# One transformer layer on one core: new places for the first feed-forward weights, the turned x1 and the attention's DMAs

## The chip, the core and the metric

The kernel runs on one core of one Trainium2 chip. The metric is the device time of one execution in microseconds (us). TensorE is called PE, VectorE DVE, ScalarE ACT, GpSimd POOL and SyncE SP. In this kernel SP only issues DMAs.

## The reference

A post-norm layer on x of shape (4, 512, 512), in float32: attention with 32 query heads and 8 key/value heads of 16, with rotary embedding and a causal mask, then a feed-forward part of width 1792 whose weights are made from two arrays each.

```python
x = _layernorm(x + attn(x, Wq, Wk, Wv, Wo))
x = _layernorm(x + ffn(x, w1, mean_w1, w2, mean_w2, w3, mean_w3))
# in ffn, for each of the three pairs:
d = w - base
W = base + jnp.mean(jnp.abs(d)) * jnp.sign(d)
h = silu(x @ W1.T) * (x @ W3.T);  out = h @ W2.T
```

## The kernel before

Everything is written out by hand: for each engine a program of its own, and semaphores between them, so each engine's order is the order of the code. Large products are done as three products of a high and a low part (`three`, L1071 to L1073).

**Attention.** `sections` runs five sections, one for each batch b = 0 to 3 and a last one (b = 4) without scores of its own. A section has eight steps `st`, one for each key/value head g, and each step is a loop over 11 units n. In a step PE computes for head g the scores whose row minima are taken (`pass1`, L1170, minima on DVE, L900), for head g - 2 the scores again, with the maximum folded in (`pass2`, L1187 and the mask L1189), whose exponentials ACT takes (`exp_unit`, L672), and for heads g - 2 and g - 3 the products with V (`pv`, L1198). Into the units are put one tile of a projection (steps 0, 1, 2, 4, 5, 6), the output projection of the batch before (steps 4 to 7, L1071), and in the last section the transposes of x1 (`turn_x1`, L1120).

**Rotary tiles.** A projected tile is multiplied by DVE (L888 to L892), added on POOL (L529), and split into three bf16 parts: ACT writes part 0 (`high`, L660), POOL the rest (L533), ACT part 1 (`middle`, L664), POOL part 2 (`low`, L537). SP then stacks the parts into Qs with 3, 2 and 1 DMAs (`stack_q`, L386). All six count on one semaphore `q_in`, and `high` of the next tile waits for all six of the tile before. DVE's next product (L888) waits for `low`.

**Output of a head.** ACT copies it (`o_copy`, L679), SP writes it to `o_dram` (L458), and after every second head reads two pieces back, Oc (L468) and the sums den (L469). DVE takes the reciprocal (L1015), SP writes and spreads it (L454, L483), POOL multiplies (L576), ACT and POOL split the result (L722, L584). In SP's program the reads of Oc and den stand between the stacking of part 1 and that of part 2, behind a wait until the write to `o_dram` has landed.

**Mean of |w - base|.** 42 pieces of 512 KB of the weights (`load_co`, L379) are loaded by SP, two a step in steps 0 to 6 of sections 0 to 2, into two buffers; POOL takes the difference (`diff`, L546) and ACT the absolute sum (`abs_sum`, L683, in units 8 and 10). The two diffs stand on POOL's program on either side of the normalising (L576) and of `low`.

**Into the feed-forward part.** The weights of its first tile are loaded when section 4 begins (`load(0, 0)`, L371), differenced on POOL in step 0 (L513), given their sign on ACT in step 1 (`sign`, L619), and made in DVE in step 1 (`weights`, L771 to L776). Twelve tiles of x1 (batches 0 to 2) are transposed in steps 0 and 1, six in each, through PSUM banks 0 and 1; ACT writes each one's high part XH (`turned_high`, L652) and DVE its low part XL (`turned_low`, L855). Then `begin_ffn` on PE does three `gate_up` products of 24 matmuls each. The feed-forward part has 56 units of 36 matmuls.

## Time and profile before

| | us |
|---|---|
| median of 3 runs | 952.8 |
| lowest and highest of them | 952.06, 953.29 |
| the profiled execution, its own time | 955.65 |
| its span | 953.9 |

In the profile each engine's busy time stands beside its idle time and what ended that idle time. The step borders used below are the starts of the first `pass1` matmul of a step (from step 0 of the last section on, of its first exponential). Attention runs from about 34 us to 465 us, the feed-forward part from there to about 938 us.

### The profile page before, as it was taken

Reading aid. Unit: us, or ns where it says so; the run is one execution under the profiler, and the core shown is the slowest. Engines: PE = TensorE matmul, PEld = TensorE weight load, DVE = VectorE, ACT = ScalarE, POOL = GpSimd, SP = SyncE. Lnnn points to the kernel's source line nnn. Section 1 sums busy time; section 2 is a strip of 40 time slices with the busy share of each in tenths; the row PEclk is TensorE's granted clock in tenths of the full one; section 3 lists DMA queues with packets and bytes.
Section 4 is the critical chain, followed back from the end, with each engine's and each line's share of the span. In section 5 each row is a group of like instructions: output and inputs, shape, how many; then the busy total and the mean of one; then the engine's idle time right before and its main releaser. Section 6 shows DMA issues by size and latency. Waiting matters only on the chain.

```text
span 953.9 us, 15456 instructions
## 1 busy us (share of the span) xinstructions
PE 881.5 (92%) x5186; PEld 619.4 (65%) x5186; DVE 703.1 (74%) x1867; ACT 343.8 (36%) x677; POOL 275.4 (29%) x338
## 2 busy tenths in 40 slices
PE   4489899899989999999899999999999999999993
PEld 3245445455545555455687888888888888888882
DVE  8587758677766677676669877777787778777876
ACT  3247657555665555557611110111111111111114
POOL 2355536644466433312242011101101110110012
PEclk9689989999989999999999999999999999999997
DMA  6956787863675545413231011101110111010004
GB/s 207 152 154 180 193 211 203 195 156 96 200 176 153 141 88 134 95 46 108 74 126 67 25 42 67 67 0 66 66 66 0 66 66 46 20 66 0 1 1 176
DMA packets 49690, 95.26 MB, mean 100 GB/s; under 512 B 11424, under 2 KB 25760, under 8 KB 48608
## 3 DMA queue, kind: packets, MB, share of 16 engines
q1 hardware_dynamic: 49200, 94.13, 35.6%
q10 hardware_dynamic: 432, 0.39, 0.4%
q8 instruction: 32, 0.52, 0.2%
q14 instruction: 26, 0.21, 0.1%
HBM read 66.72 MB, written 14.02 MB: 85 GB/s over the span
## 4 chain that ended last, share of the span: by engine, by line
PE 74%; DVE 12%; DMA 5%; issue 3%; ACT 2%; POOL 1%; SPq 1%; ACTq 0%; POOLq 0%; DVEq 0%
PE PS L1071 19%; PE PS L1073 18%; PE PS L1072 18%; PE PS L1170 6%; PE PS L1198 5%; DVE masked L900 5%; PE PS L1187 5%; PE PS L1189 2%; DMA Qs<-parts 2%; DMA o_dram<-Oe 1%; DMA Qs<-masked 1%; DVE rp L892 1%; DVE y L799 1%; ACT y L630 1%; DVE bnst L926 1%
## 5 line engine op out<-in xcount | busy, mean ns | idle before, releaser
L900 DVE CUSTOM_DVE_ANT_0 masked<-PS,mkw 128x384 bf16<-128x384 f32 (+3 forms) x512 | 226.4, 486 | 97.5 <-PE PS L1170 96.3
L672 ACT ACTIVATE Pt<-PS 128x512 f32<-128x512 f32 (+1 forms) x352 | 188.9, 561 | 134.5 <-PE PS L1189 133.3
L1071 PE MATMUL PS<-XH,WH 128*128 128x512 f32 x448 | 174.5, 390 | 2.4 <-DVE XL L855 2.4
L1073 PE MATMUL PS<-XH,WL 128*128 128x512 f32 x448 | 174.3, 389 | 0.0
L1072 PE MATMUL PS<-XL,WH 128*128 128x512 f32 x448 | 174.3, 389 | 0.0
L624 ACT ACTIVATE sg<-PS 128x512 f32<-128x512 f32 x56 | 33.5, 599 | 366.6 <-PE PS L1073 366.6
L1170 PE MATMUL PS<-Ks,Qs 96*128 96x384 bf16 (+3 forms) x512 | 134.5, 316 | 33.3 <-DVE negM L900 18.5
L1187 PE MATMUL PS<-Qs,Ks 99*128 99x256 bf16 (+3 forms) x512 | 142.7, 312 | 9.1 <-ACT Pt L672 7.2
L513 POOL TENSOR_TENSOR Wr<-Wr 128x512 f32<-128x512 f32 x42 | 54.1, 1317 | 307.3 <-DMA Wr<-wall 307.3
L799 DVE TENSOR_TENSOR y<-PS,y 128x512 f32<-128x512 f32 x224 | 139.5, 682 | 0.0
L1170 PEld LDWEIGHTS PS<-Ks,Qs 96*128 96x128 bf16 x512 | 41.5, 100 | 104.4 <-DVE negM L900 54.7
L1189 PE MATMUL PS<-idb,mkw 128*128 128x128 bf16 x512 | 103.4, 227 | 0.0
L1071 PEld LDWEIGHTS PS<-XH,WH 128*128 128x128 f32 x448 | 84.1, 188 | 20.4 <-DVE XL L855 3.1
L1073 PEld LDWEIGHTS PS<-XH,WL 128*128 128x128 f32 x448 | 84.1, 188 | 17.6
L1072 PEld LDWEIGHTS PS<-XL,WH 128*128 128x128 f32 x448 | 84.1, 188 | 17.3
L1071 PE MATMUL PS<-WH,hH 128*128 128x512 f32 x224 | 87.6, 391 | 0.2 <-POOL hL L603 0.2
L1072 PE MATMUL PS<-WL,hH 128*128 128x512 f32 x224 | 87.2, 389 | 0.0
L1073 PE MATMUL PS<-WH,hL 128*128 128x512 f32 x224 | 87.2, 389 | 0.0
L1198 PE MATMUL PS<-Pt,V 128*32 128x512 f32 (+3 forms) x1024 | 87.2, 461 | 0.0
L788 DVE TENSOR_TENSOR hf<-PS,hb 128x512 f32<-128x512 f32 x53 | 36.7, 692 | 66.3 <-PE PS L1073 66.2
L1189 PEld LDWEIGHTS PS<-idb,mkw 128*128 128x128 bf16 x512 | 52.5, 103 | 25.0 <-issue 4.4
L546 POOL TENSOR_TENSOR y<-y 128x512 f32<-128x512 f32 x42 | 53.7, 1279 | 48.1 <-DMA y<-wall 48.0
(114 smaller groups left out, 1229.9 us busy)
## 6 DMA issues: line engine op xcount, KB each, us to landing
y<-wall SPq DMA_DIRECT2D x42, 512.0 KB, 6.1
Wr<-wall SPq DMA_DIRECT2D x42, 512.0 KB, 4.8
Qs<-parts SPq DMA_DIRECT2D x90, 128.0 KB, 4.0
o_dram<-Oe SPq DMA_DIRECT2D x32, 256.0 KB, 3.1
Oc<-o_dram SPq DMA_DIRECT2D x16, 256.0 KB
y<-x SPq DMA_DIRECT2D x4, 1024.0 KB, 6.5
Inv<-inv_dram SPq DMA_DIRECT2D x16, 256.0 KB
xraw<-xt SPq DMA_DIRECT2D x14, 256.0 KB, 4.8
```

The lines of the kernel that those rows point to most:

```text
L513: pool.tensor_tensor(w[:, 0], w[:, 0], w[:, 1], ALU.subtract).then_inc(w_diff, 1)
L546: pool.tensor_tensor(co[:, c % 2, 0], co[:, c % 2, 0], co[:, c % 2, 1], ALU.subtract).then_inc(co_diff, 1)
L672: act.activation(Pt[t][:, h:h + m, :], PS[:, BANKS_P2[(g[0] * NU + n) % 3], 0:m * w].rearrange("p (m w) -> p m w", m=m), ACT.Exp, scale=SC ...
L799: dve.tensor_tensor(yt, PS[:, BANK_Y + t, :], yt, ALU.add).then_inc(y_free, 1)
L900: least = dve.tensor_tensor_reduce(masked[:, (g[0] * NU + n) % 2, i * w:(i + 1) * w], bank, mkw[:, S - w:S], -1.0, -MASKED, ALU.add, ALU.m ...
L1071: pe.matmul(dst, stH, moH, start=(k == 0), stop=False)
L1072: pe.matmul(dst, stH, moL, start=False, stop=False)
L1073: return pe.matmul(dst, stL, moH, start=False, stop=(k == n - 1))
L1170: last = pe.matmul(bank[:, i * w:(i + 1) * w], Qs[0:ROWS, GH * g[1] + h0 + i, P * t:P * (t + 1)], Ks[0:ROWS, g[1], 0:w], start=True, stop= ...
L1187: pe.matmul(bank[:, i * w:(i + 1) * w], Ks[0:ROWS + 3, g[1], P * t:P * (t + 1)], Qs[0:ROWS + 3, GH * g[1] + h0 + i, P * t:S], start=True, ...
L1189: last = pe.matmul(bank[:, i * w:i * w + P], mk, idb[:], start=False, stop=True)
L1198: last = pe.matmul(PS[32 * h:32 * (h + 1), BANK_O, P * t:S], V[:, t, g[1], :], Pt[t][:, h, :], start=(t == 0), stop=(t == QT - 1), tile_po ...
```

## The change

SP's order is new. den is read directly from Oe, for each head, ahead of the write to `o_dram`; the read of Oc (`gather`) and the write of the reciprocals (`keep_inverse`) open the following step, so that nothing stands between the stacking of parts 1 and 2. `q_in` and `k_kept` have one semaphore for each part, and `high`, `middle` and `low` each wait for their own part only (`part_free`); `low` had no such wait. The weight pieces of the means are issued by ACT, one in unit 0 and one in unit 9 of a step, and are used in steps 1 to 7 in place of 0 to 6. Three of the four loads of x into y are issued by ACT in step 0 of sections 1 to 3. On POOL the normalising goes behind `low` and the second diff, except in step 4. The reciprocal on DVE is at unit 2 in place of 7.

In the last section the transposes are spread four to a step over steps 0 to 2, in banks 6 and 7, and DVE makes both parts of eight of the twelve. The first feed-forward weights are loaded in step 4 of section 3, differenced in step 6, signed in step 7, and made in steps 0 and 1 of section 4. The 24 matmuls of the first gate and up product go between the transposes of step 2. The two first `silu` stand at the heads of steps 3 and 4 on DVE, and both sigmoids at the head of step 3 on ACT.

```diff
-ADD_AT, STAT_AT, MAX_AT, DEN_AT = 1, 3, 3, 7
+ADD_AT, STAT_AT, MAX_AT, DEN_AT = 1, 3, 3, 2
+CO_LOAD = (0, 9)
+X_LOAD = (0, 6)
+FIRST_CO = (6, 10)
+WEIGHT_LOAD, WEIGHT_DIFF = 4, 6
+SIGN_AT = {(7, 2): 0, (7, 5): 1, (7, 8): 2}
+WEIGHT_AT = {(0, 0): 0, (0, 4): 1, (1, 0): 2}
+GATE_AT = (1, 2, 3, 5, 6, 7, 8, 9)
+TURN_AT_B = ((3, 5, 7, 9), (2, 4, 6, 8), (2, 4, 6, 8))
+VECTOR_TURNS = (1, 3, 4, 5, 6, 7, 9, 11)
...
@@ SP @@
-                            if sec.nxt and st < NCO // 2:
-                                load_co(b, 2 * st)
-                                load_co(b, 2 * st + 1)
...
+                            gather(sec.tile(st, 4))
+                            keep_inverse(sec.tile(st, 4))
...
+                                sp.dma_start(den[half:half + 64, :], Oe[HD:P:2 * HD, :].rearrange("h (c x) -> h c x", x=den.shape[1])
+                                             ).then_inc(den_in, 16)
                                 sp.dma_start(o_dram[g[1] // 2, GH * (g[1] % 2):GH * (g[1] % 2) + GH], Oe[:]
                                              ).then_inc(o_kept, 16)
                             if mine:
                                 stacks(tile, b + (who == "nxt"), r + b * N_ROPE, 1)
-                            t = sec.tile(st, 3)
-                            if t:
-                                hold(sp, o_kept, t[0] * 32 + 48, passed)
...
@@ POOL @@
+                            if t and st == OUT_STEP:
+                                normalise(t)
                             if mine:
+                                part_free(pool, ps, b, 2)
                                 low(r)
+                            if sec.nxt and st:
+                                diff(b, 2 * st - 1)
+                            if t and st != OUT_STEP:
+                                normalise(t)
...
@@ ACT @@
+                    def load_co(b, c):
+                        act.wait_ge(co_abs, b * NCO + c + 1)
+                        act.dma_start(co[:, c % 2], wall[b, c]).then_inc(co_in[c % 2], 16)
...
@@ DVE @@
+                        if n in VECTOR_TURNS:
+                            dve.wait_ge(t_done, n + 1)
+                            dve.tensor_copy(XH[:, n // KT, n % KT, :], PS[:, turn_bank(n), :]).then_inc(t_copied, 1)
+                            dve.wait_ge(t_copied, VECTOR_TURNS.index(n) + 1)
...
@@ PE @@
+                    def first_gate(i):
+                        t, k = i // KT, i % KT
+                        if i == 0:
+                            pe.wait_ge(t_out, KT)
+                            pe.wait_ge(h_out, 1)
+                        if k == 0:
+                            pe.wait_ge(w_out, t + 1)
```

On SP, in steps 2 and 3 of a middle section, before the change (L386 stacks parts, L434 writes the transposed maxima):

```order
L434 DMA Qs<-mT 3x16x128
L386 DMA Qs<-parts 16x8x512 x3
L458 DMA o_dram<-Oe 128x512
L386 DMA Qs<-parts 16x8x512 x2
L468 DMA Oc<-o_dram 128x1x512
L469 DMA den<-o_dram 128x1x32
L386 DMA Qs<-parts 16x8x512
L379 DMA y<-wall 128x1024 x2
L434 DMA Qs<-mT 3x16x128
```

The same place now (L413 stacks parts, L477 writes the maxima, L460 is the read of Oc):

```order
L477 DMA Qs<-mT 3x16x128
L413 DMA Qs<-parts 16x8x512 x3
L501 DMA den<-Oe 64x1x32
L503 DMA o_dram<-Oe 128x512
L413 DMA Qs<-parts 16x8x512 x3
L460 DMA Oc<-o_dram 128x1x512
L445 DMA inv_dram<-inv 128x32
L477 DMA Qs<-mT 3x16x128
```

The last stacking DMA has moved ahead of the read of Oc, and the two weight loads have left the queue.

On ACT, steps 1 and 2 of a middle section before (L683 is the absolute sum, L672 an exponential):

```order
L672 ACTIVATE Pt<-PS 128x512
L683 ACTIVATE y,asum<-y 128x512
L672 ACTIVATE Pt<-PS 128x512 x2
L683 ACTIVATE y,asum<-y 128x512
L672 ACTIVATE Pt<-PS 128x512 x4
L660 ACTIVATE parts<-rp 128x512
L672 ACTIVATE Pt<-PS 128x384 x3
```

And now (L723 is the absolute sum, L710 an exponential, L728 a weight load):

```order
L710 ACTIVATE Pt<-PS 128x512
L723 ACTIVATE y,asum<-y 128x512
L710 ACTIVATE Pt<-PS 128x512
L728 DMA y<-wall 128x1024
L710 ACTIVATE Pt<-PS 128x512
L723 ACTIVATE y,asum<-y 128x512
L710 ACTIVATE Pt<-PS 128x512
L728 DMA y<-wall 128x1024
L710 ACTIVATE Pt<-PS 128x512 x3
L698 ACTIVATE parts<-rp 128x512
```

Two DMA issues now stand between the exponentials.

On PE, the passage from attention to the feed-forward part before (L1120 is a transpose of x1, L1071 to L1073 the gate product):

```order
L1120 MATMUL PS<-idf,y 128x128 x4
L1198 MATMUL PS<-Pt,V 32x512 x4
L1198 MATMUL PS<-Pt,V 32x384 x4
L1198 MATMUL PS<-Pt,V 32x256 x4
L1198 MATMUL PS<-Pt,V 32x128 x4
L1071 MATMUL PS<-XH,WH 128x512
L1072 MATMUL PS<-XL,WH 128x512
L1073 MATMUL PS<-XH,WL 128x512
```

And now (L1175 is the transpose):

```order
L1265 MATMUL PS<-Pt,V 32x512 x4
L1265 MATMUL PS<-Pt,V 32x384 x4
L1265 MATMUL PS<-Pt,V 32x256 x4
L1265 MATMUL PS<-Pt,V 32x128 x4
L1126 MATMUL PS<-XH,WH 128x512
L1127 MATMUL PS<-XL,WH 128x512
L1128 MATMUL PS<-XH,WL 128x512
L1175 MATMUL PS<-idf,y 128x128 x4
L1126 MATMUL PS<-XH,WH 128x512
```

Four of the twelve transposes now stand behind the last products with V, between the matmuls of the first gate product.

## Rows read from the trace of the kernel before

**Rows 1.** The page: PE's busy time and its share of the span

```profile
PE 881.5 (92%) x5186; PEld 619.4 (65%) x5186; DVE 703.1 (74%) x1867; ACT 343.8 (36%) x677; POOL 275.4 (29%) x338
```

**Rows 2.** Busy time by stretch: steps of attention, last one of the feed-forward part

```profile
core 0: us, PE busy (x) PEld busy (x) DVE busy (x) ACT busy (x) POOL busy (x), PEclk, DMA share, GB/s
...
137.50:153.04 15.54, 13.47 (x101) 7.12 (x98) 9.10 (x36) 10.12 (x23) 10.34 (x15) 0.89 0.51 165
...
248.21:259.79 11.58, 11.58 (x102) 6.70 (x98) 8.92 (x36) 8.32 (x19) 7.14 (x13) 1.00 0.59 191
...
164.71:178.61 13.90, 10.99 (x90) 5.23 (x86) 8.79 (x36) 8.66 (x19) 10.21 (x12) 0.88 0.80 173
271.47:287.95 16.48, 12.51 (x90) 5.94 (x86) 8.95 (x36) 8.86 (x19) 10.39 (x13) 0.79 0.80 177
380.83:393.77 12.94, 10.99 (x90) 5.23 (x86) 8.10 (x35) 7.42 (x15) 5.89 (x10) 0.87 0.57 109
67.51:77.40 9.89, 9.40 (x89) 4.62 (x86) 8.20 (x35) 7.51 (x17) 8.87 (x10) 1.00 0.65 162
112.48:126.39 13.91, 11.41 (x85) 5.62 (x81) 10.24 (x39) 8.33 (x17) 6.84 (x10) 0.75 0.62 162
222.68:237.10 14.42, 12.94 (x94) 7.01 (x94) 11.92 (x45) 8.76 (x16) 5.99 (x9) 0.88 0.32 68
443.02:453.24 10.22, 9.56 (x92) 5.94 (x91) 4.28 (x8) 9.22 (x20) 4.22 (x4) 1.00 0.58 208
453.24:465.63 12.39, 9.47 (x103) 5.84 (x101) 8.66 (x15) 11.23 (x23) 3.33 (x3) 1.00 0.18 62
...
540.00:560.00 20.00, 20.00 (x90) 16.58 (x89) 13.72 (x24) 1.71 (x3) 3.80 (x3) 1.00 0.23 80
```

**Rows 3.** Timeline of SP's DMA issues around step 3 of section 2

```profile
267.29 0.60 SPq L458 DMA_DIRECT2D o_dram<-Oe  x1
268.05 1.19 SPq L386 DMA_DIRECT2D Qs<-parts  x2
272.14 0.67 SPq L468 DMA_DIRECT2D Oc<-o_dram  x1
272.85 0.63 SPq L469 DMA_DIRECT2D den<-o_dram  x1
273.53 0.61 SPq L386 DMA_DIRECT2D Qs<-parts  x1
```

**Rows 4.** Timeline of ACT in that step (in brackets: idle before it, and releaser)

```profile
279.50 0.63 ACT L660 ACTIVATE parts<-rp 128x512 bf16<-128x512 f32 x1 [3.58 <-DMA Qs<-parts]
```

**Rows 5.** Timeline of POOL, steps 7 of section 0 and 1 of section 1

```profile
109.87 1.27 POOL L546 TENSOR_TENSOR y<-y 128x512 f32<-128x512 f32 x1 [3.11 <-DMA y<-wall]
...
138.07 1.26 POOL L546 TENSOR_TENSOR y<-y 128x512 f32<-128x512 f32 x1 [10.82 <-DMA y<-wall]
```

**Rows 6.** Timeline of SP's DMA issues, sections 0 and 1

```profile
31.90 13.88 SPq L379 DMA_DIRECT2D y<-wall  x4
...
127.55 0.59 SPq L475 DMA_DIRECT2D y<-x  x1
...
129.54 0.98 SPq L379 DMA_DIRECT2D y<-wall  x2
```

**Rows 7.** The tile y: landing times of its DMAs

```profile
DMA to landing us min/median/max: 2.5/5.9/10.8
```

**Rows 8.** Timeline of ACT: three DMAs that ACT issues at the start

```profile
23.86 2.02 ACTq L751 DMA_DIRECT2D Qs<-masked  x3
```

**Rows 9.** Timeline of PE where the feed-forward part begins

```profile
445.80 0.66 PE L1120 MATMUL PS<-idf,y 128*128 128x128 f32 x4 [0.15 <-DVE few L864]
...
465.63 0.50 PE L1071 MATMUL PS<-XH,WH 128*128 128x512 f32 x1 [0.91 <-DVE XL L855]
```

**Rows 10.** Timeline of DVE: a copy out of PSUM, and what a reciprocal waited for

```profile
43.43 0.69 DVE L1030 COPY vT<-PS 128x512 f32<-128x512 f32 x1
...
471.75 0.35 DVE L1015 RECIPROCAL inv<-den 128x32 f32<-128x32 f32 x1 [3.23 <-DMA den<-o_dram]
```

224 lines of the change are left out of this document (128 added, 96 removed).

## The prediction

> **What bounds the kernel now.** I read the page first. PE is busy 92% of the span [rows 1], and the feed-forward part leaves nothing to win: a stretch of 20 us there is PE from end to end, 90 matmuls, 0.22 us each [rows 2]. So the question is only where PE stands still during attention, and the share of a whole run does not say that. I therefore cut attention into its steps and asked for the busy time of each [rows 2]. What to look at is the length of steps that do the same work. Step 1 takes 11.58 us in section 2, all of it PE, but 15.54 us in section 1. Step 3 has no projection, and takes 9.89 us in section 0, yet 13.90, 16.48 and 12.94 us in sections 1, 2 and 3. Step 7 of section 0, without a projection and without an output projection, takes 13.91 us. In every long one the granted clock is also below 1, between 0.75 and 0.89: PE idled, and for some microseconds after that it was granted the lower level (1.2 GHz in place of 2.4), so that a stall costs more than its gap. The lengths of the steps hold both, so I count in lengths.
>
> Then I asked what ended the waits in those steps.
>
> **Step 3.** SP issues the write of a head's output at 267.29 and two stacking DMAs at 268.05. Then it stands until 272.14, since the read of Oc waits until that write has landed, and only behind it, at 273.53, does the last stacking DMA of the tile go out [rows 3]. ACT's `high` of the next tile wants all six DMAs of the tile before, and so sits idle for 3.58 us until 279.50 [rows 4]. The exponentials stand behind it on ACT, and PE's second pass behind those. The same order stands in sections 1 and 3.
>
> **Step 1 of section 1.** POOL's diff waits 10.82 us, until 138.07, for a weight piece [rows 5]. That piece was issued at 129.54, behind 1 MB of x at 127.55 on the same queue [rows 6]. The absolute sum and the exponentials of ACT wait behind it.
>
> **Step 7 of section 0.** A diff waits 3.11 us for its piece [rows 5], and behind it on POOL stand the normalising and `low`, for which DVE's next rotary product waits.
>
> **The change, part by part.** The sum is made against the profiled execution: span 953.9, own time 955.65 us. The median of the runs is 952.8, that is 2.85 us less, and I subtract the same sum from it.
>
> 1. *SP's order and the split semaphores (step 3).* The last stacking DMA now follows `low` directly, some 4 us earlier, and `high` needs only the three DMAs of part 0, which went out before 267.29, when today's wait ends at 279.50. Twelve microseconds are more than the longest landing in [rows 7]. This wait goes whole. What is late next? PE alone would take 9.4 to 9.9 us, as in section 0. POOL is busy 10.2 to 10.4 us in step 3 of sections 1 and 2 [rows 2]: two splits of x, three operations of the tile, two diffs, one split of the output. So I take 11.0 us there, and 10.3 in section 3, where POOL has 5.9 and no diffs: 2.9 + 5.5 + 2.6 = 11.0 us. The ends are 9.9 in each (13.6 us won) and half of my figure (5.5).
>
> 2. *Weight pieces away from x's loads (step 1 of section 1).* x's loads now come one at a time, in unit 6 of step 0, behind the two pieces that step 1 needs. Section 2 shows the step without the wait: 15.54 - 11.58 = 4.0 us.
>
> 3. *POOL's order (step 7 of section 0).* `low` no longer stands behind the normalising (1.3 us), and the piece has been issued in the step before. But step 7 now also has two diffs and two absolute sums that it had not. I take 11.5 us in place of 13.9: 2.4 us. The ends: 9.9 us for the step (4.0 won), and nothing won.
>
> 4. *The end of attention.* In steps 0 and 1 of the last section ACT is the full engine: 9.22 of 10.22 and 11.23 of 12.39 us, while PE is busy 9.56 and 9.47 [rows 2]. PE idles there for 3.6 us, the last 0.91 of them just before the first gate product at 465.63 [rows 9]. The change takes eight copies of XH and three signs off ACT in this stretch, and puts the copies on DVE at about 0.69 us each, the copy out of PSUM in [rows 10]: 5.5 us more for DVE, which is busy 12.9 of 22.6 us now and so can hold them. Four transposes go to step 2 and cost PE the same there. The 24 matmuls of the first product are the same work in another place, between transposes, where each round trip through DVE is covered by a product. So the gain is at most about what PE idles now: 3.6 us, and somewhat more, since busy times of overlapping matmuls hide small gaps. I take 3.0. The ends are 1 and 5 us. The cover that this needs is that the weights are made in time: three times DVE operations of about 2 us in units 0, 4 and 0, ahead of a use more than 8 us later.
>
> 5. *What it costs.* ACT now issues 42 pieces and three loads of x. Its three issues at the start took 2.02 us, 0.67 each [rows 8]; 45 of them are 30 us of ACT time that wasn't there, about 1.3 us a step. ACT is busy 8.3 to 8.9 us in these steps of 11.6 to 16.5 [rows 2], and its exponentials wait for PE more often than PE for them, so most of it is covered. The work queued behind an issue is the exponentials, and PE's second pass waits for those three units later. Bounds: if all is hidden, and SP's freed time brings the maxima and the stacks earlier, the cost is below nothing (-3); if ACT falls behind by half a microsecond in each of the 20 loaded steps, +10. I take +1.5, near the low end, because the nearest row, step 1 of section 2, leaves ACT 3 us free. Everything else has one answer: the layout of XH, the earlier reciprocal, den read from Oe (it takes a trip through DRAM out of a chain that has slack) come at nothing.
>
> Sum: 11.0 + 4.0 + 2.4 + 3.0 - 1.5 = 18.9 us. 952.8 - 18.9 = **933.9**, for the profiled execution 936.8.
>
> **A rule weighed.** The stretches above show the DMA engines at a share of 0.5 to 0.8 of their time [rows 2], so a piece issued by ACT meets the stacking DMAs on the same engines. The Trainium skill, page DMA: Bandwidth & Descriptors, section Issuing engines are not separate DMA queues, says just that: transfers from SP, ACT and POOL run on the same 16 engines and interleave, and another issuer saves only issue time. By that rule part 2 is worth what the new order gives and no more, which is how I have counted it; the way in which it would hurt is rival A.
>
> **Rivals.**
>
> *A: the pieces now fight with the stacks.* The piece of unit 0 is on its way just when the tile's parts are stacked and the maxima go out. If landings of the stacking DMAs grow by some microseconds, part 1 gives half (5.5) and the diffs come late in some steps: 5.5 + 3 + 1 + 3 - 4 = 8.5 us won, 944. For it: the DMA share of 0.8 in two of the step 3 rows. Against it: the bytes are the same as before, only better spread.
>
> *B: it gets slower.* The piece of unit 0 is wanted in unit 10 of the same step, after POOL's diff. Landings of y's loads run from 2.5 to 10.8 us with a median of 5.9 [rows 7]. A step of 11.6 us has some 9.5 us between the issue and the use, less 1.3 us for the diff: with a landing above 8 us ACT stands in unit 10 and the exponentials and the next issue with it. If that came in each of the 20 loaded steps, with landings of 10.8 and more, it would cost 2.6 us each, 52 us at the most; it decides against the change from 1 us a step on. At 1.5 us a step: 20.4 won, 30 lost, 962. Against it: only 1 MB blocks in one queue gave 10.8 before.
>
> *C: the end doesn't move and something follows it.* The first silu now stands ahead of the last reciprocal on DVE. That reciprocal ran at 471.75, after 3.23 us of waiting for den [rows 10]. Now den comes early, but the first product is done only near 468 (465.63 and 24 matmuls of 0.22, less 3), and a sigmoid and four DVE operations of up to 0.7 us follow, which makes about 472 again. So the chain behind it (spread, normalise, split) ends where it did, while PE comes 3 us sooner to the output projection that wants it. If it is late, part 4 gives 0 to 1 us: 936.
>
> *D: more is won.* Where stalls go, the stretches of lower clock go too, and the first steps, where four weight loads hold SP for 13.88 us [rows 6], gain as well: 13.6 + 4 + 4 + 5 + 2 = 28.6, 924.
>
> **How the numbers follow.** The forecast, with C as its near relative: 0.68 (929 to 940). A 0.13, D 0.12, B 0.04, and 0.03 for a result that cannot be told from no change. The range from 924 to 942 holds the forecast, D and the upper part of the unknown costs, and leaves out B and part of A. A measurement of this kernel can tell about 0.2% from no change, 2 us: faster 0.93, same 0.03, slower 0.04.
>
> **What would show it.** In the profile after: step 3 of sections 1 to 3 at 10 to 11 us with clock 1.0 and no wait of L698 (the new `high`) for DMA; step 1 of section 1 near 11.6; no wait of a diff for a piece longer than 2 to 3 us; steps 1 and 2 of section 2 still at 11.6 to 12 (if they are longer, term 5 is wrong); the second gate product starting 18 to 20 us earlier than now (465.63 and 24 matmuls, 471); and PE's idle time around the output projections not above that of before. It is wrong if ACT's absolute sums wait for POOL in most steps, or if the PE gaps return at the heads of steps.

## The result, and the profile after

The changed kernel takes **947.98 us** (median of 6 runs, 946.74 to 951.91), the kernel before, on the same chip, 953.23 us (median of 6, 952.06 to 956.6). The ratio is **0.9948, 95% interval 0.9926 to 0.997**: faster, by 5 us, where 18.9 were forecast. 947.98 lies above the upper end of my range, 942. The profiled execution took 951.91 us with a span of 950.1, against 955.65 and 953.9 before, so the two traces hold 3.8 us of difference.

The page of the changed kernel: PE's busy time answers to [rows 1]. The two lines on DMA issues give KB each and the median time to landing. They read 6.1 us for the weight pieces (then on SP's queue) and 4.0 us for the stacking DMAs on the page of before.

```profile
PE 877.4 (92%) x5186; PEld 617.6 (65%) x5186; DVE 707.3 (74%) x1875; ACT 339.5 (36%) x669; POOL 276.4 (29%) x338
...
y<-wall ACTq DMA_DIRECT2D x42, 512.0 KB, 5.4
...
Qs<-parts SPq DMA_DIRECT2D x90, 128.0 KB, 5.1
```

The pieces land sooner, and the stacking DMAs, which the change meant to bring forward, land 1.1 us later than before. That is a first sign that the DMAs now meet elsewhere.

Busy time by stretch in the changed kernel, in the order: step 7 of section 0; steps 0 and 1 of section 1; steps 3 and 4 of section 1; step 1 of section 2; steps 3 and 4 of section 2; step 3 of section 3; from the head of the last section to the point where the gate product starts again; and six microseconds out of step 0 of section 1. These answer to [rows 2].

```profile
core 0: us, PE busy (x) PEld busy (x) DVE busy (x) ACT busy (x) POOL busy (x), PEclk, DMA share, GB/s
112.17:121.74 9.57, 9.03 (x85) 4.29 (x82) 8.06 (x36) 7.58 (x18) 7.18 (x10) 1.00 0.54 167
121.74:141.19 19.45, 14.07 (x98) 7.47 (x94) 8.05 (x34) 7.52 (x15) 4.25 (x10) 0.82 0.84 200
141.19:152.77 11.58, 11.58 (x101) 6.70 (x98) 8.86 (x36) 7.73 (x17) 4.78 (x8) 1.00 0.46 158
...
164.44:175.76 11.32, 9.55 (x89) 4.62 (x86) 9.60 (x38) 8.12 (x18) 9.94 (x13) 1.00 0.97 173
175.76:191.40 15.64, 14.61 (x110) 8.52 (x106) 9.71 (x38) 8.59 (x19) 10.19 (x15) 1.00 0.79 191
...
245.15:258.47 13.32, 11.74 (x101) 6.72 (x98) 8.95 (x36) 7.73 (x17) 5.41 (x11) 1.00 0.59 165
...
270.14:281.46 11.32, 9.56 (x90) 4.62 (x86) 9.59 (x38) 8.08 (x17) 8.58 (x11) 1.00 0.98 170
281.46:301.09 19.63, 17.22 (x109) 10.10 (x106) 10.49 (x38) 8.57 (x19) 11.78 (x16) 0.83 0.72 169
...
378.09:388.32 10.23, 9.65 (x91) 4.88 (x88) 8.04 (x36) 7.42 (x15) 5.41 (x8) 1.00 0.53 101
...
439.18:507.48 68.30, 63.66 (x387) 46.98 (x386) 47.16 (x80) 25.46 (x47) 18.28 (x15) 0.98 0.21 75
...
122.00:128.00 6.00, 0.62 (x5) 0.23 (x3) 0.93 (x8) 0.72 (x2) 0.42 (x3) 0.90 1.04 199
```

The same view of the kernel before, for stretches that stand in no group above: step 0 of section 1, step 4 of section 2, and from the head of the last section to the restart of the gate product.

```profile
126.39:137.50 11.11, 11.11 (x98) 6.39 (x94) 7.87 (x34) 5.43 (x11) 0.63 (x3) 1.00 1.04 268
...
287.95:302.48 14.53, 14.34 (x110) 8.52 (x106) 9.63 (x38) 8.07 (x17) 8.93 (x13) 1.00 0.51 148
...
443.02:511.23 68.21, 62.48 (x389) 47.00 (x387) 45.45 (x75) 30.76 (x58) 22.11 (x18) 1.00 0.28 101
```

Laid side by side, the steps say that **nearly every step I wanted shorter is shorter, and the step beside it has taken the time back**:

| place (us) | before | after | difference |
|---|---|---|---|
| step 7 of section 0 | 13.91 | 9.57 | -4.34 |
| step 0 of section 1 | 11.11 | 19.45 | +8.34 |
| step 1 of section 1 | 15.54 | 11.58 | -3.96 |
| steps 3 and 4 of section 1 | 13.90 + 14.52 | 11.32 + 15.64 | -1.46 |
| steps 3 and 4 of section 2 | 16.48 + 14.53 | 11.32 + 19.63 | -0.06 |
| steps 3 and 4 of section 3 | 12.94 + 11.50 | 10.23 + 11.66 | -2.55 |
| step 1 of section 2 | 11.58 | 13.32 | +1.74 |
| step 7 of sections 1 and 2 | 14.42 each | 12.90 each | -3.04 |
| step 7 of section 3 | 13.58 | 14.83 | +1.25 |
| head of the last section to the gate's restart | 68.21 | 68.30 | +0.09 |
| sum | | | -3.99 (the span: -3.8) |

**Step 7 and the clock.** No term of the forecast has the 3.04 us of steps 7 of sections 1 and 2, and the traces do not tie them to the change. PE has the same two gaps in such a step, 0.41 and 1.07 us, before and after. What differs is the clock that it was granted: 0.88 before [rows 2], 1.00 after. In step 7 of section 3 it is the other way round, with the same two gaps again. The windows of the changed kernel for step 7 of sections 1 and 3, and then that of the kernel before for section 3:

```profile
221.07:233.97 12.90, 11.41 (x94) 6.45 (x94) 10.97 (x44) 8.39 (x18) 7.14 (x7) 1.00 0.40 105
...
424.35:439.18 14.83, 13.35 (x97) 7.58 (x97) 12.74 (x47) 9.11 (x17) 3.30 (x7) 0.88 0.15 50
```

```profile
429.44:443.02 13.58, 12.01 (x97) 6.71 (x97) 11.17 (x45) 7.72 (x14) 2.41 (x6) 1.00 0.10 31
```

Experiment 10 runs the changed kernel a second time, and there step 7 of section 1 takes 14.43 us at 0.88.

**Step 0 of section 1.** Timeline of SP's DMA issues in the changed kernel there:

```profile
109.39 1.24 SPq L418 DMA_DIRECT2D k_dram<-parts  x2
115.46 2.65 SPq L425 DMA_DIRECT2D Ks<-k_dram  x6
118.20 1.45 SPq L460 DMA_DIRECT2D Oc<-o_dram  x1
119.70 0.45 SPq L445 DMA_DIRECT2D inv_dram<-inv  x1
120.20 0.79 SPq L477 DMA_DIRECT2D Qs<-mT  x1
```

The last two parts of K are written to DRAM from 109.39, SP stands until 115.46 for their landing, and then six stacks of K, the read of Oc, the inverse and the row maxima `mT` go out in a row. The second pass of the new section waits for the maxima. ACT's queue meanwhile: one piece of 512 KB at 110.11, another at 112.89, and a third 0.37 us behind the maxima. The first and the third in ACT's timeline of the changed kernel:

```profile
110.11 0.33 ACTq L728 DMA_DIRECT2D y<-wall  x1
...
120.57 0.34 ACTq L728 DMA_DIRECT2D y<-wall  x1
```

PE's timeline in the changed kernel, in brackets what it idled before and for what:

```profile
127.52 0.59 PE L1254 MATMUL PS<-Qs,Ks 99*128 99x512 bf16 x1 [5.38 <-DMA Qs<-mT]
```

The chain of waits of the changed kernel, one piece each over step 0 of section 1 and step 1 of section 2 (start, duration from issue to landing):

```profile
120.20 7.19 DMA Qs<-mT
...
238.14 8.85 DMA Qs<-mT
```

The maxima are 12 KB, and took 7.19 us on DMA engines that were full (share 1.04 from 122 to 128 in the windows above). PE stands for 5.38 us and the step grows by more, 8.34 us, with a granted clock of 0.82: after the gap PE was granted 1.2 GHz for a while. The engines were as full in this step before (1.04), without a gap. There the timeline of SP's DMA issues of the kernel before has

```profile
121.12 0.80 SPq L434 DMA_DIRECT2D Qs<-mT  x1
```

and the chain of waits of the kernel before has their landing:

```profile
121.12 5.02 DMA Qs<-mT
```

They had landed at 126.14, 0.25 us ahead of the step's start at 126.39. The step now starts 4.65 us earlier, at 121.74, and the maxima go out only 0.92 us earlier: that makes them 3.73 us later against the step. Their longer landing, 7.19 us in place of 5.02, adds 2.17 us. So the larger part is order in time: what the change won in step 7 was the time in which they had landed.

**Step 4 of section 2.** DVE's timeline in the changed kernel:

```profile
284.54 0.43 DVE L935 CAST xH<-xraw 128x512 fp32r<-128x512 f32 x1 [1.71 <-DMA xraw<-xt]
...
442.84 0.74 DVE L825 SCALAR_TENSOR_TENSOR Wr<-Wr,few 128x512 f32<-128x512 f32 x1
...
444.69 0.68 DVE L910 CAST XH<-PS 128x512 fp32r<-128x512 f32 x1
```

In its first row the split of x waits for its load, which was issued at 278.63, 2.83 us ahead of the step, and took 5.88 us, not far from the 5.4 us that is the median of these loads. In the kernel before it was issued at 282.15, 5.80 us ahead of the step. With step 3 five microseconds shorter, the split comes before its data. The other rows are from the last section:

**The end of attention.** DVE makes the second weight of the feed-forward part (1.93 us of DVE in three operations, from 442.84 to 444.77) and only behind it the two halves of the turned x1. PE wants the second half, XL, before its next transpose:

```profile
446.15 0.66 PE L1175 MATMUL PS<-idf,y 128*128 128x128 f32 x4 [1.83 <-DVE XL L914]
```

Waits of the changed kernel by engine and line (total us, times, longest). The first row is the wait of a diff for its piece; it was 48.0 us in 15 waits with a longest of 10.8 before. The second is the wait of the second pass for the maxima; before there was one of 1.8 us, in step 1 of section 1.

```profile
POOL y L582 <- DMA y<-wall: 6.9, 4, 2.4
...
PE PS L1254 <- DMA Qs<-mT: 7.0, 2, 5.4
```

### The profile page after: what moved, and what is told of

Read it like the earlier page. It is cut to its first block, busy times and chain, and to the rows that moved or that the text cites. A ratio compares the mean times of both kernels' runs of the same rounds, so it can differ in the third digit from the quotient of the medians.

```text
span 950.1 us, 15560 instructions
## 1 busy us (share of the span) xinstructions
PE 877.4 (92%) x5186; PEld 617.6 (65%) x5186; DVE 707.3 (74%) x1875; ACT 339.5 (36%) x669; POOL 276.4 (29%) x338
## 4 chain that ended last, share of the span: by engine, by line
PE 73%; DVE 13%; DMA 6%; issue 2%; ACT 2%; SPq 1%; POOL 1%; ACTq 0%; DVEq 0%; POOLq 0%
PE PS L1126 19%; PE PS L1127 18%; PE PS L1128 18%; PE PS L1237 6%; PE PS L1265 5%; DVE masked L955 5%; PE PS L1254 5%; PE PS L1256 2%; DMA Qs<-mT 2%; DMA o_dram<-Oe 1%; DMA Qs<-parts 1%; DMA Qs<-masked 1%; DVE rp L947 1%; DVE y L853 1%; ACT y L668 1%
## 5 line engine op out<-in xcount | busy, mean ns | idle before, releaser
L710 ACT ACTIVATE Pt<-PS 128x512 f32<-128x512 f32 (+1 forms) x352 | 188.0, 560 | 149.4 <-PE PS L1256 148.4
L1254 PE MATMUL PS<-Qs,Ks 99*128 99x256 bf16 (+3 forms) x512 | 140.3, 308 | 7.1 <-DMA Qs<-mT 7.0
L1256 PE MATMUL PS<-idb,mkw 128*128 128x128 bf16 x512 | 101.1, 223 | 0.0
L1265 PE MATMUL PS<-Pt,V 128*32 128x512 f32 (+3 forms) x1024 | 84.0, 448 | 0.0
L1254 PEld LDWEIGHTS PS<-Qs,Ks 99*128 99x128 bf16 x512 | 51.2, 100 | 12.9 <-issue 9.6
```

The source lines that it names most:

```text
L710: act.activation(Pt[t][:, h:h + m, :], PS[:, BANKS_P2[(g[0] * NU + n) % 3], 0:m * w].rearrange("p (m w) -> p m w", m=m), ACT.Exp, scale=SC ...
L1254: pe.matmul(bank[:, i * w:(i + 1) * w], Ks[0:ROWS + 3, g[1], P * t:P * (t + 1)], Qs[0:ROWS + 3, GH * g[1] + h0 + i, P * t:S], start=True, ...
L1256: last = pe.matmul(bank[:, i * w:i * w + P], mk, idb[:], start=False, stop=True)
L1265: last = pe.matmul(PS[32 * h:32 * (h + 1), BANK_O, P * t:S], V[:, t, g[1], :], Pt[t][:, h, :], start=(t == 0), stop=(t == QT - 1), tile_po ...
```

## Theories, and the experiments

**Theory 1, full DMA engines.** ACT now sends each piece early and SP sends the stacks early, so that at the section borders and in steps 3 and 4 they run together, and small transfers that PE's work waits for (maxima, x's tiles) land late among the bytes. **Theory 2, SP's order.** The maxima stand behind the keeping of K, its six stacks and the read of Oc in SP's stream, and are late for that. At the end of attention: the weights stand ahead of XL on DVE. Differences of well under 1% are at stake, so the comparison is made on the lengths of the steps named, and the ratios carry their intervals.

**1. Fewer bytes.** Each piece from the third on is an eighth as large, so the kernel leaves out most of the sum |w - base|, and its means are not those of the layer.

```diff
-                        act.dma_start(co[:, c % 2], wall[b, c]).then_inc(co_in[c % 2], 16)
+                        w = 512 if b == 0 and c < 2 else 64
+                        act.dma_start(co[:, c % 2, :, 0:w], wall[b, c][:, :, 0:w]).then_inc(co_in[c % 2], 16)
```

> The changed kernel, but each weight piece for the means (all but the first two) is loaded with 64 of its 512 columns, an eighth of the bytes; the number of DMAs, their order and all waits stay. So it sums a part of old data, and its means are wrong. In the changed kernel step 0 of section 1 takes 19.45 us, because the maxima (Qs<-mT), issued at 120.20, land 7.19 us later, and step 1 of section 2 takes 13.32 us, where they land after 8.85 us. Theory 1 (the DMA engines are too full: pieces issued by ACT lie beside the small transfer): landings fall to 3 to 5 us, step 0 of section 1 comes to 11 to 13 us, step 1 of section 2 to 11.6, and x's tiles 2 and 3 arrive in time for step 4 of section 2 (19.63 now, 14.6 then). Sum: 12 to 14 us below the changed kernel, near 935. Theory 2 (SP's order: the maxima are issued late, behind the stacking of K, the read of Oc and the reciprocals): step 0 stays above 16 us, and the whole is at most 4 us below the changed kernel.

Measured: 939.96 us, ratio 0.9881 (0.9863 to 0.9899); profiled execution 934.28. Windows of this kernel: step 0 of section 1 and step 4 of section 2.

```profile
121.08:132.19 11.11, 11.11 (x97) 6.38 (x94) 7.87 (x34) 7.35 (x16) 4.19 (x10) 1.00 0.98 193
...
270.01:284.98 14.97, 14.45 (x110) 8.52 (x106) 9.95 (x38) 8.88 (x20) 10.37 (x15) 1.00 0.64 137
```

19.45 became 11.11 and 19.63 became 14.97; step 1 of section 2 is 11.58 again. The order on every queue is that of the changed kernel, only the bytes are gone, so at the border of sections 0 and 1 the bytes make the new wait, and theory 1 holds there. For the two places in section 2 this is less firm: they came out near these lengths in experiment 10 too, with all the bytes. The median is 5 us above the 935 expected. Timeline of SP's DMA issues of this kernel, the stacks of K and the maxima:

```profile
111.47 2.65 SPq L425 DMA_DIRECT2D Ks<-k_dram  x6
...
116.92 0.79 SPq L477 DMA_DIRECT2D Qs<-mT  x1
```

The stacks go out 4.0 us earlier than in the changed kernel (115.46), and the maxima 3.3 us earlier (120.20), although nothing on SP was moved and the step began only 0.7 us earlier: SP stands for the writes of K until 111.47 here, 2 to 3 us behind their issue at 108.74, and until 115.46 there. So the bytes act on the landing that SP stands for, and with it on the time at which the maxima go out. How much of the 8 us won in the whole belongs to the change is for experiment 9.

**2. Maxima first on SP.**

```diff
-                            gather(sec.tile(st, 4))
-                            keep_inverse(sec.tile(st, 4))
                             m = sec.use("max", st)
...
                                 sp.dma_start(Qs[ROWS:ROWS + 3, h:h + GH, :], mT[:]).then_inc(max_in, 16)
+                            gather(sec.tile(st, 4))
+                            keep_inverse(sec.tile(st, 4))
```

> The changed kernel, but in each step SP issues the maxima (Qs<-mT) ahead of the read of Oc and of the reciprocals, in place of behind them. Theory 2 (SP's order): in step 7 of section 0 they go out at about 118.2 instead of 120.20 and no longer lie behind 256 KB of Oc in the queue, so they land some 3 us sooner; step 0 of section 1 falls from 19.45 to 14 to 16 us (the gap of 5.4 and the stretch at half clock behind it shrink), the whole by 3 to 5 us against the changed kernel, to about 944. Theory 1 (the DMA engines are too full): the landing takes as long as before from its issue, 1 to 2 us come back, and the rest stays.

Measured: 982.97 us, ratio **1.0322** (1.0299 to 1.0346), slower, which neither theory expected. Step 0 of section 1 is 20.60 us, and step 0 of section 2 is 22.47, where the changed kernel has 11.18. The chain of waits in the first, and ACT's wait there (total us, times, longest):

```profile
122.45 5.23 DMA inv_dram<-inv
...
129.15 11.18 DMA o_dram<-Oe
```

```profile
ACT Oe L719 <- DMA o_dram<-Oe: 12.4, 2, 9.2
```

The inverse (16 KB) takes 5.23 us to land at 127.68. SP stands in order for its landing before it may send the spread, and only behind that comes the write of a head's output, which then takes 11.18 us. ACT's copy into Oe, and the exponentials behind it, wait for the buffer that it reads. In step 0 of section 2 the same chain has a write of 13.27 us. One place in SP's stream was moved, and the wait moved from the maxima to two other transfers, and grew. As a cure this move fails, since what is put behind the maxima has its own chain on SP. It does not show that SP's order is without part in their lateness.

**3. x's tiles split three units later.**

```diff
-SPLIT_X = {(2, 10): (0, 1), (4, 0): (2,), (4, 1): (3,)}
+SPLIT_X = {(2, 10): (0, 1), (4, 3): (2,), (4, 4): (3,)}
```

> The changed kernel, but DVE takes the high parts of x's tiles 2 and 3 in units 3 and 4 of step 4 in place of units 0 and 1. In the changed kernel step 4 takes 15.63 us in section 1 and 19.63 us in section 2, where it took 14.5 in both before; DVE waits there 1.7 us for xraw<-xt, loaded only 5.9 us earlier, with the minima behind it. Theory: step 3 got shorter, the load of those tiles did not start sooner, and so the wait moved from step 3 to step 4; with the read three units later DVE doesn't wait, step 4 comes back to 14.5 to 15 us in both, and the whole falls by 4 to 6 us, to 942 to 944. Rival: DVE's wait is an accident of the profiled execution, POOL's split then comes too late for the projection in units 7 and 9, and nothing is won or 1 to 2 us are lost.

Measured: 948.44 us, ratio 0.9939 (0.9916 to 0.9961). Windows of this kernel, step 4 of section 2:

```profile
283.20:297.54 14.34, 14.20 (x110) 8.53 (x106) 10.30 (x38) 8.52 (x19) 11.10 (x16) 1.00 0.82 212
```

19.63 became 14.34. One trace would not be enough for this, as the changed kernel has 15.67 here in experiment 10. But the five profiled executions with the changed order, whole pieces and the early splits have 15.14 to 19.63 in this step (the changed kernel twice, experiments 4, 6 and 7), and the three with the later splits 14.33 to 14.72 (3, 8 and 11). So in section 2 the early splits cost the step 1 to 5 us, by another amount in each execution. The kernel as a whole cannot be told from the changed one, where 4 to 6 us were expected: step 3 of section 2 is 12.49 (12.48 in experiment 10, with no edit), and step 4 of section 1 is 16.24, where ACT stands 4.52 us for the landing of a head's output and PE 1.74 us behind it.

**4. Weights of the feed-forward part behind the turned x1.**

```diff
-WEIGHT_AT = {(0, 0): 0, (0, 4): 1, (1, 0): 2}
+WEIGHT_AT = {(0, 0): 0, (1, 0): 1, (1, 10): 2}
```

> The changed kernel, but DVE makes the second weight of the first tile in unit 0 of step 1 (was unit 4 of step 0) and the third in unit 10 of step 1 (was unit 0). In the changed kernel PE stands 1.83 us at 446.15 for XL, which stands behind that second weight on DVE, and a stretch of half clock follows at 447.6 to 451.0. Theory: without it step 0 of the last section falls from 11.56 to 9.5 to 10 us and the whole by 2 to 3.5 us, to about 945. Rival: the wait only moves to the next transposes or to the gate product, since DVE has the same work to do in all before it: no difference.

Measured: 946.65 us, ratio 0.9933 (0.9915 to 0.995). Windows of this kernel: the head of the last section to the restart of the gate product, and its step 0.

```profile
435.62:500.69 65.07, 61.97 (x388) 46.62 (x386) 49.08 (x81) 25.36 (x48) 19.49 (x16) 1.00 0.22 79
...
435.62:443.91 8.29, 8.21 (x82) 4.86 (x81) 5.84 (x11) 7.15 (x16) 3.42 (x3) 1.00 0.11 40
```

The stretch is 65.07 us long, 3.2 less than in the profiled execution of the changed kernel and 1.6 less than in its second one (66.68, experiment 10), and its step 0 takes 8.29 us in place of 11.56. The gap before the transpose is gone. In the whole the intervals overlap.

**5. One move of SP's order, in the kernel before.** The part-2 stack goes ahead of the reads of Oc and den.

```diff
                                 stacks(tile, b + (who == "nxt"), r + b * N_ROPE, 1)
+                            if mine:
+                                stacks(tile, b + (who == "nxt"), r + b * N_ROPE, 2)
                             t = sec.tile(st, 3)
...
-                            if mine:
-                                stacks(tile, b + (who == "nxt"), r + b * N_ROPE, 2)
```

> The kernel before with one edit: the reads of Oc and den stand behind the stacking of part 2 in SP's program, not ahead of it. Semaphores and everything else are as before. Theory (the wait only moves): the last stacking DMA goes out some 4 us earlier, ACT's wait for it (3.58 us in step 3 of section 2) goes, and step 3 of sections 1 to 3 falls from 13.90, 16.48 and 12.94 to 11 to 12.5; but the load of x's tiles 2 and 3 does not start earlier, so DVE waits for it in step 4, which gets 1 to 5 us longer than 14.5; the whole stays within 3 us of before. Rival (my prediction's first term): step 3 falls and step 4 stays at 14.5, the whole is 8 to 11 us faster.

Measured: 948.23 us, ratio 0.9940 (0.9918 to 0.9962). Windows of this kernel, steps 3 and 4 of section 2:

```profile
270.68:280.80 10.12, 9.41 (x90) 4.62 (x86) 8.63 (x36) 6.37 (x13) 6.15 (x8) 1.00 0.81 184
280.80:299.31 18.51, 16.16 (x109) 9.01 (x106) 9.72 (x38) 10.23 (x23) 13.14 (x18) 0.91 0.60 165
```

Step 3 falls to 10.12, 10.12 and 9.86 us in the three sections, 13.2 us less than before in sum and even more than in the changed kernel. Step 4 grows to 15.92 and 18.51 in sections 1 and 2, with waits for xraw of 3.9 us and for the maxima of 2.0 us in the second. It is a single edit, without ACT's queue and without the new end, and it gives as much as the whole change. The payback in step 4 thus belongs to the shorter step 3, whatever queue the pieces are on. The kernel is 6 us faster than before, between what the theory (3 at most) and the rival (8 to 11) had said.

**6. The DMA part of the change alone,** with the old end of attention. The edit's core:

```diff
-WEIGHT_LOAD, WEIGHT_DIFF = 4, 6
-SIGN_AT = {(7, 2): 0, (7, 5): 1, (7, 8): 2}
-WEIGHT_AT = {(0, 0): 0, (0, 4): 1, (1, 0): 2}
+WEIGHT_LOAD, WEIGHT_DIFF = 99, 99
+SIGN_AT = {(1, 2): 0, (1, 5): 1, (1, 8): 2}
+WEIGHT_AT = {(1, 5): 0, (1, 8): 1}
...
-VECTOR_TURNS = (1, 3, 4, 5, 6, 7, 9, 11)
+VECTOR_TURNS = ()
...
-                                if not sec.cur and st == 2 and n in GATE_AT:
+                                if False:
```

> The changed kernel without its part at the end of attention: first weights loaded, differenced and signed where they were before, twelve transposes in steps 0 and 1, ACT makes all high parts, first gate product in one block behind attention. SP's order, the split semaphores, ACT's loads and POOL's order are the changed ones. Theory: the changed end gives nothing in the profile (from the start of the last section to the same point of the feed-forward part 68.3 us against 68.2), so this run lies within 1.5 us of the changed kernel. Rival (my prediction's fourth term): the changed end is worth 3 us, and this run is 3 us slower than the changed kernel, near 951.

Measured: 945.91 us, ratio 0.9908 (0.9873 to 0.9944). Windows of this kernel, the head of the last section to the restart of the gate product:

```profile
435.96:505.12 69.16, 62.43 (x389) 46.99 (x387) 46.39 (x75) 30.66 (x58) 21.04 (x17) 1.00 0.25 90
```

The old end takes 69.16 us here and 68.21 in the kernel before; the new one 68.30 in the changed kernel, and 66.68 in its second profile (experiment 10). In the whole, the kernel without the new end is no slower than the one with it: the intervals overlap. As written, the new end is worth nothing that can be measured. Step 7 of section 3 takes 14.97 us here, with the signs where they were before: its growth from 13.58 does not come from them.

**7. Pieces spread away from the border of sections 0 and 1.** The piece of unit 9 in step 7 goes to unit 4 of step 0, that of unit 0 to unit 8, x's load to step 4.

```diff
-X_LOAD = (0, 6)
+X_LOAD = (4, 2)
...
-                                if n == CO_LOAD[0] and (sec.nxt and st > 1 or sec.cur and sec.prev and st == 0):
-                                    load_behind(b * NCO + (2 * st - 3 if st else -1))
-                                if n == CO_LOAD[1] and sec.nxt and st:
+                                if n == CO_LOAD[0] and sec.nxt and st > 1:
+                                    load_behind(b * NCO + 2 * st - 3)
+                                if sec.cur and sec.prev and st == 0 and n in (4, 8):
+                                    load_behind(b * NCO + (-2 if n == 4 else -1))
+                                if n == CO_LOAD[1] and sec.nxt and 0 < st < 7:
```

> The changed kernel with the bytes of a section's border moved: the piece that ACT issues in unit 9 of step 7 goes out in unit 4 of the next step 0, the one of unit 0 in unit 8, and x's load in unit 2 of step 4 in place of unit 6 of step 0. Same bytes, same number of DMAs, all on ACT's queue. Theory (the engines are full just where the maxima, K's stacks and the head's output must land): step 0 of section 1 falls from 19.45 to 11.1 to 13 us, step 1 of section 2 from 13.32 to 11.6, step 4 may gain 1 us of wait; the whole is 6 to 9 us below the changed kernel, near 940. Rival (SP's queue alone sets the landings): no change of step 0.

Measured: 947.74 us, ratio 0.9939 (0.9909 to 0.9969). Windows of this kernel, steps 0 and 1 of section 1:

```profile
121.97:133.08 11.11, 11.11 (x97) 6.39 (x94) 7.87 (x34) 7.24 (x15) 3.59 (x7) 1.00 0.77 161
133.08:151.04 17.96, 14.64 (x102) 7.82 (x98) 8.96 (x36) 7.94 (x17) 5.41 (x11) 0.81 0.50 144
```

Step 0 is whole again, 11.11 us: the piece that stood 0.37 us behind the maxima is gone, while those of unit 9 of step 6 and unit 0 of step 7 still run. The edit is not all of it, since the maxima went out at 118.72 in this trace, 1.5 us earlier, behind writes of K that landed sooner; experiment 11 is the cleaner one on this. But the moved pieces now meet the maxima of step 1, PE waits 3.3 us for those, and step 1 takes 17.96. The crowd moved one step on, and the whole is not the 940 expected.

**8. Edits 3, 4 and 7 together.**

```diff
-X_LOAD = (0, 6)
+X_LOAD = (4, 2)
...
-SPLIT_X = {(2, 10): (0, 1), (4, 0): (2,), (4, 1): (3,)}
+SPLIT_X = {(2, 10): (0, 1), (4, 3): (2,), (4, 4): (3,)}
...
-WEIGHT_AT = {(0, 0): 0, (0, 4): 1, (1, 0): 2}
+WEIGHT_AT = {(0, 0): 0, (1, 0): 1, (1, 10): 2}
```

> The run before this one in the list, with the two later reads of x's tiles (units 3 and 4 of step 4) and the two later weights (unit 0 and unit 10 of step 1 of the last section) added. Theory: the three are separate waits and add up: step 4 of sections 1 and 2 at 14.5 to 15, step 0 of the last section at 8.3, the whole 12 to 15 us below the changed kernel, near 934, where the run with pieces of an eighth of the bytes stood in its profile (934.28). Rival: they feed on each other, and the whole is no better than the spread pieces alone.

Measured: 945.71 us, ratio 0.9895 (0.9866 to 0.9925), in runs from 933.99 to 951.61. The profiled execution is the fastest of them: steps 0 and 1 of section 1 take 11.55 and 13.13 us in it, step 4 of section 2 14.33, step 0 of the last section 8.28. So the parts add up in that trace, and the median loses some 12 us of it again. With so little room the same program may fall on one side or the other of a wait; this is argued, as the other runs have no trace.

**9. The kernel before with pieces of an eighth.** The edit of experiment 1, made in SP's `load_co`; the means are again not those of the layer.

> The kernel before, but each weight piece for the means (all but the first two) is loaded with an eighth of its columns, so its means are wrong; SP's order and all waits stay. Theory (both kernels are held by landings on full DMA engines): POOL's waits for pieces go (48.0 us before), step 1 of section 1 falls from 15.54 to 11.6, step 7 of section 0 from 13.9 to 11 to 12, and step 3 of sections 1 to 3, which waits for a landing of o_dram between two stackings, from 13.90, 16.48 and 12.94 to 11 to 13; the whole 8 to 14 us below before. Rival (SP's order alone makes the waits of step 3): step 3 keeps its length in all three, and the whole gains 5 to 7 us at most.

Measured: 947.08 us, ratio 0.9939 (0.9915 to 0.9963). Step 7 of section 0 falls from 13.91 to 11.01 us and step 1 of section 1 from 15.54 to 13.01. Step 3 falls in sections 1 and 2, from 13.90 and 16.48 to 11.21 and 11.40, and not in section 3 (14.09, 12.94 before). Step 4 grows by about 1 us behind the shorter ones, to 15.48 and 15.45. Windows of this kernel, step 3 of section 2:

```profile
262.58:273.98 11.40, 9.40 (x90) 4.72 (x86) 8.77 (x36) 7.62 (x17) 8.61 (x10) 1.00 0.56 98
```

So the wait of step 3 in the old order was itself in large part a matter of bytes: SP stands there for the landing of a write. The rival, by which step 3 keeps its length in all three, is wrong in two of them, and the theory's 8 to 14 us for the whole did not come either. By the ratios, small pieces win 0.61% in the kernel before and 0.67% in the changed one (0.9881 against 0.9948): in the whole nearly the same. So experiment 1's time is not the change's gain freed of the bytes: of its 1.19%, the pieces' size gives about half with either order, and the change the other half, as it does with whole pieces. The bytes cause the new wait at the border; in the medians they had cost the old order as much, in other steps.

**10. The changed kernel once more,** beside experiments 9 and 11, with no edit.

> The changed kernel once more, on the same chip and beside the same runs of before as the other kernels of this list, to see which of its stalls come back in another execution. Theory (landings on full engines, each a matter of which transfers meet): step 0 of section 1 well above 11.1 again, by another amount than 8.3 us, and the total at 0.994 to 0.996 of before. Rival: the two long steps were accidents of one execution, and this profile is some 10 us shorter.

Measured: 947.75 us, ratio 0.9949 (0.9929 to 0.9969). Windows of this profiled execution: step 0 of section 1, and the head of the last section to the restart of the gate product.

```profile
122.15:141.64 19.49, 13.14 (x97) 7.01 (x93) 8.00 (x34) 7.41 (x15) 4.25 (x10) 0.82 0.83 200
...
438.38:505.06 66.68, 62.02 (x387) 46.66 (x385) 46.98 (x80) 25.46 (x47) 18.08 (x15) 1.00 0.22 77
```

The result repeats, and so does the long step 0, 19.49 us, with a gap of 6.35 us for the maxima. It is 18.16 to 18.62 us in experiments 3, 4 and 6, which leave this place as it is. Step 4 of section 2 was 15.67 this time and step 1 of section 2 11.60, so these two of the new waits come and go from one execution to the next, or change their size, and the border of sections 0 and 1 is the one that stands.

Other parts of the table are not steady either. Steps 3 of sections 1 and 2 take 12.48 us each here, with a clock of 0.86, in place of 11.32; steps 7 of sections 1 and 2 take 14.43 and 14.37, so that nothing is left of the 3.04 us won there; and the head of the last section is shorter by 1.62 us, with the same wait for XL (1.84 us) and a clock of 1.00.

**11. No pieces at the border.** The pieces of sections 1 and 2 are used in steps 2 to 7 only, so that none is issued between unit 0 of step 7 and unit 9 of step 1, the four that are left over in steps 0 and 1 of section 3, where no tiles of Q or K are made. Experiments 3 and 4 are in it.

```diff
-X_LOAD = (0, 6)
+X_LOAD = (4, 2)
+SLOTS = [(0, st) for st in range(1, 8)] + [(b, st) for b in (1, 2) for st in range(2, 8)] + [(3, 0), (3, 1)]
...
-                                if n == CO_LOAD[0] and (sec.nxt and st > 1 or sec.cur and sec.prev and st == 0):
-                                    load_behind(b * NCO + (2 * st - 3 if st else -1))
-                                if n == CO_LOAD[1] and sec.nxt and st:
-                                    load_behind(b * NCO + 2 * st - 2)
+                                j, up = slot(b, st), slot(*divmod(b * NKV + st + 1, NKV))
+                                if n == CO_LOAD[0] and j:
+                                    load_co(*divmod(2 * j + 1, NCO))
+                                if n == CO_LOAD[1] and up:
+                                    load_co(*divmod(2 * up, NCO))
```

> The changed kernel with the later reads of x's tiles and the later weights (units 3 and 4 of step 4; unit 0 and unit 10 of step 1 of the last section), x's load in step 4, and no weight piece at all loaded from unit 0 of step 7 to unit 9 of step 1 of the following section: the 42 pieces are used in steps 1 to 7 of section 0, 2 to 7 of sections 1 and 2, and 0 and 1 of section 3. Theory (steps 0 and 1 of a section are where the stacks of K and Q, the maxima and x's tiles already fill the engines): steps 0 and 1 of section 1 come to 11.1 to 11.6 each in the profile, the whole to 928 to 935, and the unprofiled runs scatter less than the 934 to 952 of the run with all three edits. Rival: the first steps stay at 24 us or more together even without pieces, since the stacks alone fill the engines; then the whole is 940 or more.

Measured: **938.3 us**, ratio 0.9883 (0.9825 to 0.9941), profiled execution 934.84. Windows of this kernel, steps 0 and 1 of section 1:

```profile
121.41:133.92 12.51, 11.26 (x97) 6.39 (x94) 7.96 (x34) 7.34 (x15) 4.24 (x10) 1.00 0.68 162
133.92:145.50 11.58, 11.58 (x101) 6.70 (x97) 8.87 (x36) 6.58 (x13) 2.33 (x6) 1.00 0.41 134
```

The chain of waits of this kernel, in step 0 of section 1:

```profile
119.15 3.77 DMA Qs<-mT
```

It loads every byte and does all the work, and the two steps take 24.09 us together where the changed kernel takes 31.03 and the kernel before 26.65. The writes of K take as long to land as in the changed kernel (4.91 us against 5.06), the piece behind the maxima is gone, and they land in 3.77 us in place of 7.19; PE waits 1.25 us for them in place of 5.38. This is the fastest of the kernels that do the whole computation, 0.6% to 1.75% under the kernel before by its interval. Its four runs lie between 934.84 and 947.34 and its interval just overlaps with that of the changed kernel beside it, so that the 1.0% between their medians (938.3 and 947.75) is less firm. It missed the 928 to 935 that were expected, and its runs scatter over 12.5 us, which is hardly less than in experiment 8.

## Why the prediction was wrong, step by step

**Which step failed.** The question that each term asked was "what is late next?", and I answered it with the busy times of PE and POOL. The right answer was a transfer: at the border of sections 0 and 1 the maxima, on DMA engines that were already full, and in step 4 the load of x, whose landing was an ordinary one and whose issue had not moved with the step. The share of 0.5 to 0.8 by which I judged them is a mean over a step; at the border it is 1.04 for six microseconds (as it was in step 0 of section 1 before, a stretch that the prediction did not weigh), and more bytes nearby also hold up the landings for which SP stands. Rival A, with 8.5 us won and a chance of 0.13, names the right resource and the maxima, but not the places: step 3 did give its gain, and no diff came late. The measured gain was smaller still, 5.25 us. The sign that the forecast itself named for being wrong, PE gaps at the heads of steps, came at the head of step 0.

**Term 1 (SP's order and the split semaphores, 11.0 us).** The wait of `high` is gone, and step 3 itself gave 2.58 + 5.16 + 2.71 = 10.45 us, with a clock of 1.00 in each, near the 11.0 that I took (8.12 in experiment 10, where two of the three ran at 0.86). What I left out is step 4 behind it, which grew by 1.12, 5.10 and 0.16 us. What it waits for had been issued to suit a slower step 3: x's tiles in section 2, and in section 1 more the write of a head's output, for which ACT stands 2.5 us. Net 4.07 us, and 6.53 in experiment 10, where step 4 took back 1.59. With the splits three units later that step is 14.3 to 14.7 us in three kernels (experiment 3), so in section 2 it is the wait for xraw that made it long. Experiment 5 brings the same exchange with one edit in the kernel before.

**Terms 2 and 3 (pieces away from x's loads, POOL's order; 4.0 + 2.4 us).** At their places 3.96 and 4.34 us came: term 2 as forecast, term 3 at its upper end. Step 0 between them gave back 8.34. I had looked at the diffs alone, and not asked what step 0 needs when it starts 4.65 us earlier: its maxima, which stand on SP behind the landing of K's parts, the six stacks and the read of Oc. Net 0.04 us lost. The pieces at that place are needed for it: the step is 11.11 to 12.51 us in the four kernels whose piece behind the maxima is small or gone (experiments 1, 7, 8 and 11), and 18.16 to 20.60 in the six that leave it.

**Term 4 (the end of attention, 3.0 us).** Net nothing. The 1.25 us lost in step 7 of section 3 look like a price of the signs that now stand there and are not: experiment 6 has 14.97 us without them, experiment 4 13.38 with them. They come with the granted clock, 0.88 and 1.00. The failed sentence is the one on cover: that three times 2 us of DVE lie 8 us ahead of their use. I asked who uses the weights, and not who is queued behind them on DVE. It was XL in unit 4, the next thing that PE's transpose wants; PE stood 1.83 us there, and the step takes 11.56 us in place of 10.22. Experiment 4 finds the 3 us by moving the weights, 68.30 to 65.07, and experiment 11 again with 64.41. So the size was near for an end that was not the one written; in the medians it can't be told (experiment 4).

**Term 5 (cost of ACT's issues, -1.5 us).** ACT's timeline above has its issue of a piece at 0.33 and 0.34 us, half of what I took from the start of the kernel [rows 8]. Step 2 of section 2, fully loaded with pieces, is 11.68 before and 11.67 after. No cost is seen, and rival B, by which ACT would stand for late pieces, did not come: four waits of a diff with 6.9 us in all. Rival C was right in its number for this end (0 to 1 us) and not in its reason: nothing on the path behind the first silu took the 3 us, they were lost ahead of it.

**What no term had.** Steps 7 of sections 1 and 2 gave 3.04 us of the 3.99 between the two traces, and step 1 of section 2 took 1.74; neither came again in experiment 10. The first trace's 3.99 us are thus made up in good part of what the prediction did not speak of.

**What came as forecast:** the three named waits went, and no diff waits longer than 2.4 us for its piece. The second gate product, though, starts at 467.05, 4 us earlier than the 471.07 of before, and not 18 to 20.

**The rule weighed.** That pieces from ACT's queue and transfers from SP's meet on the same engines is what experiment 1 shows: with ACT's pieces cut to an eighth, the writes of K that SP had issued landed about 3 us sooner. The Trainium skill, page DMA: Bandwidth & Descriptors, section Issuing engines are not separate DMA queues, says it, and these traces agree. I had used the rule to say that the move brings no bandwidth, and should have used it to ask which other transfer pays when the pieces come earlier.

**What stays open.** The share of each of the K stacks, the Oc read and the piece at 120.57 in the late maxima was not separated; in experiment 11 the landing fell by 3.4 us with that piece away. Why the same gaps of 0.41 and 1.07 us in step 7 come with a clock of 0.88 in one execution and 1.00 in another is not shown. Why the medians of experiments 1 and 8 lie 6 and 12 us above their profiled executions is not shown. Why small pieces are worth no more in the medians of the changed kernel than in those of the one before (0.67% and 0.61%), where the traces have more, is open with it. Whether the splits' move (experiment 3) is worth anything in the whole cannot be told from these runs.

## What to carry to other kernels

Where a wait is removed in a pipeline of DMAs, price the transfers of the next step and not only the busy time of the engines: they were issued to suit the slower step, and they come late, measured from the step's start, when yours begins sooner. Ask of each load that is moved earlier what small transfer runs in its stretch, and read the DMA share over a few microseconds there, not over the step. Take a second profile before you put a name to a step that changed by 1 to 3 us, and look at the granted clock in both. And for work put on an engine "well ahead of its use", look at who is queued behind it on that engine, since it is seldom the user of the result that waits.
